# Where a graph network's first projection runs, how its edges are packed for the sort, and where its buffers lie

## The chip, the cores and the metric

The kernel runs on one core of a Trainium2 chip. A core has TensorE (PE: matrix products into the accumulator memory PSUM), VectorE (DVE), ScalarE (ACT), GpSimd (POOL) and SyncE (SP, which here only issues DMAs). The metric is the device time of one execution in microseconds; lower is better.

## The reference

1250 nodes with 768 features pass two residual layers over one list of 20,000 edges (source, destination, relation). What matters here is the first:

```python
h = maximum(layernorm(x), 0)
h = (h @ W1.T).reshape(n, 8, 128)            # first projection: 8 heads of 128
a_src = einsum('nhc,hc->nh', h, att_src)     # two scores per node and head
a_dst = einsum('nhc,hc->nh', h, att_dst)
e = leaky_relu(a_src[src] + a_dst[dst], 0.2)
m = segment_max(e, dst)                      # per destination and head
ex = exp(e - m[dst])
alpha = ex / (segment_sum(ex, dst)[dst] + eps)
out = segment_sum(alpha[:, :, None] * h[src], dst)
```

A second attention layer with one head of 768 follows, the residual sum, a second layer norm, a relational convolution (34 weight matrices, chosen by the edge's relation) and a graph convolution.

## The kernel before

Nodes lie in ten tiles of 128 (`NT`), edges in 160 columns of 125 (`EC`). The program is a row of blocks; inside a block each engine has a queue of its own, written out by hand, and waits on semaphores. A block begins on all engines when the last engine has left the one before it. Nothing is reordered, so an instruction that waits holds up everything behind it on its engine.

**First block (lines 357 to 617).** Two things share it. *The sort* puts every edge into a slot of its destination's bucket. VectorE counts the buckets, TensorE turns the totals into prefix sums (line 579), and VectorE makes of them each edge's tile and place. Then each of the 160 columns is moved: VectorE builds one-hot matrices (lines 492, 494, 496) and TensorE multiplies them, so that each edge's values land in its slot of PSUM (`place_columns`, line 573). Since the one-hots are 16-bit, an edge's values are cut into three: the low byte of the source (`e_low`), relation and middle bits (`e_rel`), and destination with the top bits (`e_dst`), the last made by ScalarE out of the second with a ratio (line 389). A ring of 12 columns (`RING_E`) decouples the engines. *The projection* takes W1, turned in 48 pieces (line 588), with 16 score columns folded out of the attention vectors behind it (line 594). For each node tile ScalarE normalises (`relu`), TensorE turns it (line 565), ScalarE moves it out (line 400), and TensorE multiplies by 512 + 512 + 16 columns (line 610). VectorE copies the result out of PSUM (lines 529, 531). 48 columns of the sort go ahead of the tiles, the other 112 between them. At the end VectorE unpacks the slots (lines 535 to 556).

**Second block.** Edge slots are counted into `C` (destination by source, and by relation), which is turned into `CT`. `C` was blanked by GpSimd in the first block. From `C` a 16-bit `mask` is made.

**Third block, maxima and heads (lines 857 to 1015).** VectorE takes, for 8 heads and 10 tiles, a masked row maximum (line 939). GpSimd gathers slots. ScalarE runs a loop of 95 turns (`REL_TILES // 2`) over the message table: where a pair of message tiles isn't in use, it fills the two with any finite numbers (line 908), in the other turns it only counts. When the maxima are there, TensorE turns them (line 1005), SyncE writes and reloads them as rows, and the loop over heads begins.

**Fourth block** projects for the second layer. **Fifth block (lines 1187 to 1296)** is the second attention: scores and exponentials on ScalarE and VectorE, then for each tile TensorE's products (line 1296, four results of 2 banks each in PSUM), VectorE's residual and layer norm (lines 1271 to 1282), ScalarE's row into one of two buffers (line 1232), SyncE's store of it (line 1204). ScalarE waits with row j for the store of row j - 2. **The last blocks** are the two convolutions (line 1493 for its messages, line 1613 for the sum over edges).

Of the kernel before, what the change touches and what calls it, by code (L numbers as in the profile page):

```python
# [6 lines left out]
P = 128  # L7
NODES = 1250
DIM = 768
# [40 lines left out]
def gnn_kernel(nc, x, src, dst, etype, W1, as1, ad1, b1, W2, as2, ad2, b2,  # L50
# [29 lines left out]
    with top:  # L80
# [25 lines left out]
        region_h = keep("region_h", [P, NT * HEADS * HCOLS])  # L106
# [17 lines left out]
        x_sb = region_x[:, :].rearrange("p (j i) -> p j i", i=DIM)  # L124
        x2 = x_sb
        mask = region_x[:, 0:NT * NP // 2].bitcast(bf16).rearrange("p (j s) -> p j s", s=NP)
        hA = region_h[:, :].rearrange("p (j h c) -> p j h c", h=HEADS, c=HCOLS)
# [165 lines left out]
        counting = ExitStack()  # L293
        C = holder(counting)("C", [P, NT, CC])
        s_c0 = sem("counts_blank")
        early = CT[:, :, :].rearrange("p j s -> p (j s)")
        with ExitStack() as st:
            sb = holder(st)
            w1 = region_h[:, 0:HEADS * DIM].rearrange("p (h i) -> p h i", i=DIM)
            W1T, H0T = KD * (HID + 2 * HEADS), 2 * KD * P  # L300
            w1T = early[:, 0:W1T].rearrange("p (k c) -> p k c", k=KD)
            h0T = early[:, W1T:W1T + H0T].rearrange("p (u k n) -> p u k n", u=2, k=KD)
            hot = early[:, W1T + H0T:W1T + H0T + NT * EC].rearrange("p (b c) -> p b c", b=NT)
            run = early[:, W1T + H0T + NT * EC:W1T + H0T + 2 * NT * EC].rearrange("p (b c) -> p b c", b=NT)
            attc = sb("attc", [P, HEADS, 2])
# [4 lines left out]
            rows_sb = sb("rows_sb", [80, 2, P])  # L310
# [7 lines left out]
            e_low = sb("e_low", [P, EC])  # L318
            e_rel = sb("e_rel", [P, EC])
            e_dst = sb("e_dst", [P, EC])  # L320
            e_ratio = sb("e_ratio", [P, EC])
# [7 lines left out]
            RING_AT = W1T + H0T  # L329
            IN_AT = RING_AT + RING_E * 3 * P // 2  # L330
            CMP_AT = IN_AT + RING_E * DST_TILES // 2
            hot_place = early[:, RING_AT:IN_AT].bitcast(bf16).rearrange("p (u f s) -> p u f s", u=RING_E, f=3)
            hot_in = early[:, IN_AT:CMP_AT].bitcast(bf16).rearrange("p (u s) -> p u s", u=RING_E)
            cmps = early[:, CMP_AT:CMP_AT + GROUPS * NT].rearrange("p (g t) -> p g t", t=NT)
            si = sb("sorted_i", [P, 3, DST_TILES], i32)
            real = sb("real", [P, DST_TILES])
            sflat_f = sb("sorted_flat", [P, DST_TILES])
# [6 lines left out]
            s_col, s_colr, s_colu = (sem(n) for n in ("column_hot", "column_ratio", "column_used"))  # L344
            pj = Projection("w1", KD, [512, 512, 2 * HEADS])

            def columns(j):
                each = (EC - FIRST) // NT
                extra = (EC - FIRST) % NT
                at = FIRST + j * each + min(j, extra)  # L350
                return range(at, at + each + (1 if j < extra else 0))

            LEAD = (range(0, 16), range(16, 32), range(32, FIRST))
            F_LOW, F_MIX, F_DST = 0, 1, 2
            placed = (PS[:, 5, 0:DST_TILES], PS[:, 5, DST_TILES:2 * DST_TILES], PS[:, 6, 0:DST_TILES])

            with nc.Block() as block:
                @block.sync
                def _(sp):
# [3 lines left out]
                    with nc.allow_non_contiguous_dma(reason="attention vectors as columns"):  # L363
                        sp.dma_start(attc[:, :, 0], as1.rearrange("h c -> c h")).then_inc(s_att, 16)
                        sp.dma_start(attc[:, :, 1], ad1.rearrange("h c -> c h")).then_inc(s_att, 16)
# [3 lines left out]
                    sp.wait_ge(s_rows, 2)  # L369
                    for c in range(2):  # L370
                        sp.dma_start(uv_rows[80 * c:80 * c + 80, :], rows_sb[:, c, :]).then_inc(s_moved, 16)
                    all_moved(sp, 2)

                @block.gpsimd
                def _(pool):
# [1372 lines left out]
```

## Time and profile before

| | |
|---|---|
| median of 3 runs | 2689.73 us (2689.68 to 2690.38) |
| the profiled execution | 2689.82 us, span 2688.0 us |
| TensorE busy | 2291.7 us (85%) |
| VectorE busy | 1501.8 us (56%) |
| ScalarE busy | 785.8 us (29%) |
| GpSimd busy | 811.2 us (30%) |
| first block ends on VectorE | 244.78 us, the second begins at 245.15 |
| maxima and heads begin | 440.56 us |

The profile is one execution. A timeline row has start, duration, engine, line, operation, what it writes and reads, and in brackets how long the engine had been idle and what released it. A busy TensorE is not one at its peak: an fp32 product runs in two passes, and each pass is an instruction of its own in the counts.

### The profile page before, as it was taken

The numbers are of one execution on the slowest core, as the hardware profiler recorded it, in microseconds if no ns is written. First come the engines' busy times: TensorE is split into PE (matmuls) and PEld (weight loads), VectorE is DVE, ScalarE is ACT, GpSimd is POOL, SyncE is SP. The second block draws the span as 40 slices with busy tenths as digits, with TensorE's granted clock in tenths as the row PEclk, the third lists the DMA queues.
The fourth block names the chain that finished last, engine by engine and source line by source line (L and its number), as shares of the span: only waits on it lengthen the run. The fifth ranks groups of instructions, "written<-read, shape, count | busy, mean of one in ns | idle before, by whom it ended". The sixth has DMA issues, their size and how long they took to land. (4 is left out here: it accounts for less than half of the span.)

```text
span 2688.0 us, 47751 instructions
## 1 busy us (share of the span) xinstructions
PE 2291.7 (85%) x14329; PEld 1820.2 (68%) x14374; DVE 1501.8 (56%) x2290; ACT 785.8 (29%) x1152; POOL 811.2 (30%) x821
## 2 busy tenths in 40 slices
PE   5998992027786992987999999999999997999999
PEld 4565662027775661556888888888888885555778
DVE  8756998989996375423444444444444442343322
ACT  2434761037774113102223222232222321000110
POOL 1000003877772735000222212222122223777000
PEclk8999996569998896998999999999999998999999
DMA  3000001821222105004455655556555555989012
GB/s 108 1 1 2 0 0 35 319 87 59 59 59 83 40 25 191 24 35 170 147 196 179 223 180 202 197 179 224 181 200 198 178 191 202 319 290 312 14 57 79
DMA packets 137255, 352.66 MB, mean 131 GB/s; under 512 B 28798, under 2 KB 52483, under 8 KB 137065
## 3 DMA queue, kind: packets, MB, share of 16 engines
q1 hardware_dynamic: 72728, 149.90, 16.2%
q0 software_dynamic: 37104, 127.23, 14.3%
q10 hardware_dynamic: 27360, 74.72, 7.0%
q8 instruction: 36, 0.59, 0.1%
q14 instruction: 27, 0.21, 0.0%
HBM read 257.02 MB, written 94.77 MB: 131 GB/s over the span
## 5 line engine op out<-in xcount | busy, mean ns | idle before, releaser
L1493 PE MATMUL PS<-whi,ghi 128*128 (+1 forms) x1752 | 470.4, 350 | 0.0
L1493 PE MATMUL PS<-whi,glo 128*128 (+1 forms) x1752 | 450.2, 338 | 0.0
L1493 PE MATMUL PS<-wlo,ghi 128*128 (+1 forms) x1752 | 449.9, 338 | 0.0
L168 POOL DMA_INDIRECT slot_of<-slot_table,slot_at x176 | 213.1, 1211 | 482.7 <-issue 482.7
L1377 ACT CAST ghi<-PS 128x768 fp32r<-128x768 f32 x147 | 117.7, 801 | 752.1 <-issue 359.6
L1493 PEld LDWEIGHTS PS<-wlo,ghi 128*128 128x128 f32 x1752 | 271.3, 189 | 43.8
L1493 PEld LDWEIGHTS PS<-whi,glo 128*128 128x128 f32 x1752 | 265.4, 188 | 40.9
L1493 PEld LDWEIGHTS PS<-whi,ghi 128*128 128x128 f32 x1752 | 268.1, 189 | 30.9
L1423 DVE TENSOR_TENSOR glo<-PS,ghi 128x768 fp32r<-128x768 f32 x147 | 140.8, 958 | 259.4 <-ACT ghi L1377 259.4
L1436 DVE COPY mo<-PS 128x768 f32<-128x768 f32 x136 | 130.0, 956 | 240.4 <-PE PS L1493 240.4
L1015 PE MATMUL PS<-region_h,tt 128*128 x1600 | 207.4, 290 | 63.6 <-DVE tt L988 63.6
L168 POOL DMA_INDIRECT weight<-inv_count,weight_at x176 | 205.3, 1166 | 151.5 <-issue 151.5
L1015 PEld LDWEIGHTS PS<-region_h,tt 128*128 128x128 f32 x1600 | 196.4, 203 | 74.7 <-issue 74.7
L1351 POOL CAST gidx<-rtab 128x1 int32 (+1 forms) x137 | 49.3, 360 | 645.7 <-PE PS L1479 645.7
L1613 PE MATMUL PS<-mg,hotd 128*128 128x512 f32 x704 | 229.6, 489 | 16.9 <-DMA mg<-msg_dram,slot_of 15.5
L1613 PEld LDWEIGHTS PS<-mg,hotd 128*128 128x128 f32 x704 | 134.5, 191 | 111.9 <-issue 87.0
L1559 POOL DMA_INDIRECT mg<-msg_dram,slot_of x176 | 169.6, 964 | 86.0 <-PE PS L1613 46.9
L1429 DVE TENSOR_TENSOR wlo<-wraw,whi 128x1536 f32 (+1 forms) x102 | 173.3, 1754 | 37.2 <-ACT whi L1382 37.2
L1354 POOL DMA_INDIRECT gx<-h_dram,gidx x137 | 155.0, 1131 | 111.2 <-POOL gidx L1351 107.7
L1296 PE MATMUL PS<-region_h,pr 128*128 128x512 f32 (+1 forms) x400 | 133.8, 493 | 28.2 <-DVE pr L1262 28.2
L1382 ACT CAST whi<-wraw 128x1536 f32 (+1 forms) x102 | 144.1, 1478 | 12.4 <-issue 12.4
L1479 PE MATMUL PS<-ident,gx 128*128 128x128 f32 x882 | 121.5, 274 | 21.2 <-DMA gx<-h_dram 15.5
(287 smaller groups left out, 3281.9 us busy)
## 6 DMA issues: line engine op xcount, KB each, us to landing
wraw<-in_L_gnn_W_rel_dram SPq DMA_DIRECT2D x34, 2304.0 KB
msg_dram<-mo ACTq DMA_DIRECT2D x136, 384.0 KB, 2.3
msg_dram<-region_h ACTq DMA_DIRECT2D x54, 384.0 KB, 5.9
rows_v<-uv_rows SPq DMA_DIRECT2D x16, 640.0 KB, 5.6
region_x<-in_x_dram SPq DMA_DIRECT2D x2, 3456.0 KB
ct_dram<-CT SPq DMA_DIRECT2D x1, 6400.0 KB
region_h<-ct_dram SPq DMA_DIRECT2D x10, 640.0 KB, 5.0
rows_m<-m_rows SPq DMA_DIRECT2D x8, 640.0 KB, 7.0
```

The lines of the kernel that those rows point to most:

```text
L168: pool.indirect_dma_start(result[:, t:t + 1], None, table, bass.IndirectOffsetOnAxis(index[:, t:t + 1], 0)).then_inc(done[c % 2], 16)
L1015: last = nc.tensor.matmul(PS[:, 4 * g + j // 3, (j % 3) * HCOLS:(j % 3 + 1) * HCOLS], tt[:, k % SLOTS, j * P:(j + 1) * P], hA[:, k, ds(h, ...
L1296: last = nc.tensor.matmul(banks(2 * (j % 4), 1024)[:, a:a + w], pr[:, k, j * P:(j + 1) * P], hB[:, k, a:a + w], start=(k == 0), stop=(k == ...
L1354: pool.indirect_dma_start(gx[:, u, :], None, h_dram, bass.IndirectOffsetOnAxis(gidx[:, u, :], 0)).then_inc(s_gx[u], 16)
L1382: nc.scalar.copy(whi[:, slot, k:k + 2, :].rearrange("p o k n -> p (o k n)"), wraw[:, k:k + 2, :].rearrange("p k n -> p (k n)")).then_inc(s ...
L1423: v.tensor_tensor(glo[:, u, :, :].rearrange("p k n -> p (k n)"), banks(6 * u, DIM), ghi[:, u, :, :].rearrange("p k n -> p (k n)").bitcast( ...
L1429: last = v.tensor_tensor(wlo[:, slot, k:k + 2, :].rearrange("p o k n -> p (o k n)"), wraw[:, k:k + 2, :].rearrange("p k n -> p (k n)"), wh ...
L1436: v.tensor_copy(mo[:, u, :], banks(2 + 2 * u, DIM)).then_inc(s_mo, 1)
L1479: last = nc.tensor.transpose(banks(6 * u, DIM)[:, k * P:(k + 1) * P], gx[:, u, k * P:(k + 1) * P], ident[:, :])
L1493: last = nc.tensor.matmul(banks(2 + 2 * u, DIM)[:, a:a + w], g[:, u, k, :], w_[:, slot, k, a:a + w].rearrange("p o n -> p (o n)"), start=( ...
L1559: pool.indirect_dma_start(mg[:, u, :], None, msg_dram, bass.IndirectOffsetOnAxis(slot_of[:, t:t + 1], 0)).then_inc(s_mg[u], 16)
L1613: last = nc.tensor.matmul(banks(2 * g, DIM)[:, a:a + w], hotd[:, u, :], mg[:, u, a:a + w], start=(q == 0), stop=(q == GT - 1))
```

## The change

The score columns leave the wide projection: the attention vectors, laid on a block diagonal, are multiplied with W1 (line 576 of the new kernel), and the scores of all tiles come from 18 products with 16 rows (line 595). The wide product itself is moved into the third block, where ScalarE copies it out of PSUM. All ten turned tiles (`h0T`) and the turned W1 are kept until then. In the sort an edge's source, relation and destination place become one integer below 2^24, which is moved as one fp32 value by one fp32 product. `C` is blanked by ScalarE, the attention vectors come by GpSimd's queue, the fill of unused message tiles stands on SyncE in the fifth block, and many buffers are laid into three shared regions.

```diff
-        region_h = keep("region_h", [P, NT * HEADS * HCOLS])
+        region_h = keep("region_h", [P, NT * CC])
+        h0T = region_x[:, :].rearrange("p (j k n) -> p j k n", j=NT, k=KD)
+        region_p = holder(counts_life)("region_p", [P, NT * NP])
+        mask = region_p[:, 0:UPPER].bitcast(bf16).rearrange("p (j s) -> p j s", s=NP)
+        w1T = region_p[:, UPPER:UPPER + KD * HID].rearrange("p (k c) -> p k c", k=KD)
...
 # first block, GpSimd
-                    pool.memset(C[:, :, :].rearrange("p j c -> p (j c)"), 0.0).then_inc(s_c0, 1)
+                        pool.dma_start(diagonal[:, 0::2 * HEADS + 2], as1.rearrange("h c -> c h")).then_inc(s_att, 16)
+                        pool.dma_start(diagonal[:, 1::2 * HEADS + 2], ad1.rearrange("h c -> c h")).then_inc(s_att, 16)
...
 # first block, ScalarE
-                    dst_parts(LEAD[0])
+                    act.wait_ge(s_ones, 1)
+                    blank = region_h[:, :]
+                    for u in range(2):
+                        nc.scalar.activation(blank[:, u * (NT * CC // 2):(u + 1) * (NT * CC // 2)],
+                                             ones[:, 0:1].to_broadcast([P, NT * CC // 2]), ACT.Copy, scale=0.0).then_inc(s_c0, 1)
...
+                    act.wait_ge(s_foldd, 1)
+                    nc.scalar.copy(fold, banks(2, DIM)[:2 * HEADS, :]).then_inc(s_foldr, 1)
+                    act.wait_ge(s_foldt, 1)
+                    nc.scalar.copy(w1A[:, :, :].rearrange("p k c -> p (k c)"), banks(4, KD * 2 * HEADS)).then_inc(s_fold, 1)
                     act.wait_ge(s_mv, 1)
                     nc.scalar.activation(rstd[:, :], mv[:, :, 1], ACT.Sqrt, bias=eps_ln[:, :]).then_inc(s_sqrt, 1)
...
 # first block, VectorE
-                            v.tensor_scalar(hot_place[:EP, c % RING_E, F_MIX, :], iota16[:EP, 0:P], e_place[:EP, c:c + 1],
-                                            e_rel[:EP, c:c + 1], ALU.is_equal, ALU.mult)
-                            v.tensor_scalar(hot_place[:EP, c % RING_E, F_LOW, :], iota16[:EP, 0:P], e_place[:EP, c:c + 1],
-                                            e_low[:EP, c:c + 1], ALU.is_equal, ALU.mult)
+                            v.tensor_scalar(hot_place[:EP, c % RING_E, :], iota16[:EP, 0:P], e_place[:EP, c:c + 1],
+                                            e_word[:EP, c:c + 1], ALU.is_equal, ALU.mult)
                             v.tensor_scalar(hot_in[:EP, c % RING_E, :], iota16[:EP, 0:DST_TILES], e_tile[:EP, c:c + 1], None,
                                             ALU.is_equal).then_inc(s_col, 1)
...
-                        dve.wait_ge(pj.multiplied, j + 1)
-                        v.tensor_copy(hA[:, j, :, 0:HEAD_DIM],
-                                      banks(2, HID).rearrange("p (h c) -> p h c", h=HEADS))
-                        v.tensor_copy(uv[:, :, j], banks(2, HID + 2 * HEADS)[:, HID:]).then_inc(pj.taken, 1)
+                    hot_columns(TAIL)
...
 # third block, ScalarE and TensorE
+                    for j in range(NT):
+                        act.wait_ge(s_val, j + 1)
+                        nc.scalar.copy(hA[:, j, :, 0:HEAD_DIM],
+                                       banks(2 * (j % 2), HID).rearrange("p (h c) -> p h c", h=HEADS)).then_inc(s_valt, 1)
...
+                    for j in range(NT):
+                        if j >= 2:
+                            pe.wait_ge(s_valt, j - 1)
+                        for k in range(KD):
+                            for at in (0, 512):
+                                last = nc.tensor.matmul(banks(2 * (j % 2), HID)[:, at:at + 512], h0T[:, j, k, :],
+                                                        w1T[:, k, at:at + 512], start=(k == 0), stop=(k == KD - 1))
...
 # fifth block, SyncE, behind the loads of x
+                    used = sp.value_load(n_rel_tiles[0:1, 0:1], min_val=1, max_val=REL_TILES)
+                    with sp.Fori(0, REL_TILES // 2) as i:
+                        with sp.If(i * 2 >= used):
+                            for u in range(2):
+                                sp.dma_start(fill[ds(i * 2 + u, 1), :, :].rearrange("o p n -> (o p) n"),
+                                             CT[:, 0, 0:DIM]).then_inc(s_fill, 16)
+                        with sp.If(i * 2 < used):
+                            sp.sem_inc(s_fill, 32)
                     sp.wait_ge(s_cto, 16)
                     for j in range(NT):
                         sp.wait_ge(s_hb, j + 1)
                         sp.dma_start(h_dram[j * P:(j + 1) * P, :], hR[j % 2]).then_inc(s_hs[j % 2], 16)
```

TensorE's queue at the start of the first block, before (`region_h` holds W1, `CT` the rings and turned tiles, `region_x` x):

```order
L579 MATMUL PS<-tot,tri 125x10
L580 MATMUL PS<-tot,ones 128x10
L588 MATMUL PS<-ident,region_h 128x128 x48
L594 MATMUL PS<-attc,region_h 128x2 x48
L573 MATMUL PS<-CT 128x208 x144
L565 MATMUL PS<-ident,region_x 128x128 x12
L610 MATMUL PS<-CT 128x512 x2
L610 MATMUL PS<-CT 128x16
```

The same place in the changed kernel (`region_p` holds W1, `CT` the rings and x):

```order
L565 MATMUL PS<-ident,region_p 128x128 x48
L569 MATMUL PS<-tot,tri 125x10
L570 MATMUL PS<-tot,ones 128x10
L554 MATMUL PS<-CT 128x208 x16
L576 MATMUL PS<-region_p,attc 16x512
L576 MATMUL PS<-region_p,attc 16x256
```

The prefix sums (`tot`) stand behind W1's turns; the placing of columns begins ahead of the fold, with one product a column and not three.

The end of TensorE's first block, changed kernel (`region_x` holds the turned tiles, `region_p` the folded scores):

```order
L554 MATMUL PS<-CT 128x208 x8
L547 MATMUL PS<-ident,CT 128x128 x6
L554 MATMUL PS<-CT 128x208 x8
L595 MATMUL PS<-region_x,region_p 16x512 x12
L595 MATMUL PS<-region_x,region_p 16x256 x6
L601 MATMUL PS<-ident,region_p 128x16 x10
L554 MATMUL PS<-CT 128x208 x32
```

Between two turned tiles stand eight columns and no wide product; the scores come in one piece at the end, with 32 columns behind them.

SyncE in the fifth block of the changed kernel, from the load of x on:

```order
L1195 DMA region_x<-in_x_dram 128x9x768
L1197 DMA region_x<-in_x_dram 98x768
L1199 TENSOR_LOAD n_rel_tiles
L1199 ISA x2
L1200 UNCONDITIONAL_BRANCH
L1200 ISA
L1201 COMPARE_AND_BRANCH
L1203 ISA
L1203 DMA msg_dram<-CT 128x768
L1203 ISA
L1203 DMA msg_dram<-CT 128x768
```

Ahead of the row stores, which came right behind the two loads before, there is now the loop of the fill.

## Rows read from the trace of the kernel before

**Rows 1.** Waits, up to 246 us: engine, line, releaser: total us, times, longest.
```profile
DVE region_h L529 <- PE PS L610: 61.5, 9, 7.2
```
**Rows 2.** Timeline of TensorE, one tile: start, us, engine, line, operation.
```profile
205.26 3.10 PE L573 MATMUL PS<-CT 125*128 125x208 bf16 x33
208.20 0.82 PE L565 MATMUL PS<-ident,region_x 128*128 128x128 f32 x6
208.85 11.71 PE L610 MATMUL PS<-CT 128*128 128x512 f32 x36
```
**Rows 3.** Timeline of SyncE, ScalarE and TensorE in the maxima.
```profile
440.56 97.23 SPq L862 DMA_DIRECT2D rows_v<-uv_rows  x8
...
481.32 59.38 ACTq L908 DMA_DIRECT2D msg_dram<-region_h  x54
...
569.81 0.43 PE L1005 MATMUL PS<-ident,Mz 128*80 128x128 f32 x1 [134.68 <-DVE Mz L951]
```
**Rows 4.** DMA issues up to 60 us: KB each, us to landing.
```profile
region_h<-in_L_gnn_W_dram SPq DMA_DIRECT2D x1, 3072.0 KB, 12.9
```
**Rows 5.** Timeline of the start: W1's issue and turns, prefix sums.
```profile
1.91 0.42 SPq L362 DMA_DIRECT2D region_h<-in_L_gnn_W_dram  x1
...
21.50 1.95 PE L588 MATMUL PS<-ident,region_h 128*128 128x128 f32 x8
...
25.06 0.17 DVE L469 TENSOR_SCALAR tiles<-PS 128x10 f32<-128x10 f32 x1
...
32.60 16.72 PE L594 MATMUL PS<-attc,region_h 128*128 128x2 f32 x96
```
**Rows 6.** Timeline: a wide copy of ScalarE, a gather of GpSimd.
```profile
421.64 2.34 ACT L691 COPY CT<-PS 128x1280 f32<-128x1280 f32 x2
...
571.97 0.95 POOL L168 DMA_INDIRECT slot_of<-slot_table,slot_at  x1 [0.30 <-issue]
```
**Rows 7.** Timeline of VectorE, the first columns.
```profile
34.56 0.31 DVE L492 TENSOR_SCALAR CT<-iota,e_place,e_rel 125x128 bf16<-125x128 int16 x1
...
35.01 0.27 DVE L496 TENSOR_SCALAR CT<-iota,e_tile 125x208 bf16<-125x208 int16 x1
35.20 0.31 DVE L492 TENSOR_SCALAR CT<-iota,e_place,e_rel 125x128 bf16<-125x128 int16 x1
```
**Rows 8.** Groups by line, last stage: busy us, mean ns, idle us before.
```profile
L1584 DVE TENSOR_SCALAR hotd<-iota,etab,weight 128x128 f32<-128x128 int16 x176 | 49.2, 346 | 6.9 <-issue 6.9
```
**Rows 9.** Timeline of TensorE in the heads, one step.
```profile
700.56 2.49 PE L1015 MATMUL PS<-region_h,tt 128*128 x20 [0.37 <-DVE tt L988]
```
**Rows 10.** Timeline: statistics, ScalarE's table, group tables.
```profile
53.21 9.29 DVE L503 BATCH_NORM_STATS2 stats<-region_x 128x6 f32<-128x384 f32 x20
54.28 1.28 ACT L412 ACT_TABLE_LOAD   x1
...
83.74 0.69 DVE L516 TENSOR_TENSOR CT<-base,iota 128x520 f32<-128x520 f32 x1
...
85.82 0.14 DVE L522 CAST n_groups<-off 1x1 int32<-1x1 f32 x1
```
**Rows 11.** Timeline of VectorE: unpacking, and the next block's first row.
```profile
238.07 0.38 DVE L535 CAST sorted_i<-PS 128x208 int32<-128x208 f32 x1 [1.63 <-PE PS L573]
...
245.15 0.20 DVE L697 MEMSET zero<- 128x170 uint32 x1 [0.38 <-PEq L357]
```
**Rows 12.** Timeline of the fifth block: SyncE, and VectorE released by TensorE.
```profile
1045.71 0.67 SPq L1200 DMA_DIRECT2D region_x<-in_x_dram  x1
...
1099.00 0.34 SPq L1204 DMA_DIRECT2D h_dram<-row_a  x1
...
1163.62 0.16 DVE L1271 TENSOR_SCALAR rden<-PS 128x1 f32<-128x1 f32 x1 [9.46 <-PE PS L1296]
```
**Rows 13.** Windows, TensorE: stretch: us, busy, granted clock, DMA share, GB/s.
```profile
66.00:70.00 4.00, 4.00 (x21) 0.50 0.02 4
1070.00:1085.00 15.00, 8.48 (x23) 1.00 0.00 1
```

## What is predicted

> **What bounds the kernel now.** I read the page's slices first (TensorE and VectorE take turns at being full), then the waits of the stage that the change empties, then that stage's timeline from its end backwards. The stage up to 245.15 us is the one to look at. VectorE waits there 61.5 us, in nine waits, for the projection [rows 1]. One node tile shows why: TensorE spends 11.71 us on the products of one tile, 3.10 us on placing edge columns, 0.82 us on turning the next tile, all in one queue, so VectorE's columns come no faster than TensorE's products go [rows 2]. From 440.56 to 569.81 us it is the other way round. VectorE runs 80 row maxima, and TensorE does nothing for 134.68 us until the maxima are ready [rows 3]. ScalarE only issues 54 stores in that time. So TensorE bounds the first stage, VectorE the third, and the change carries some 117 us of products (ten times 11.71) from the one to the other. What limits the first stage afterwards is the sum below; I place it on the clock of the profiled execution.
>
> **Start of the sort.** VectorE waits for the prefix sums of the bucket totals, which TensorE now computes behind the 48 turns of W1 and no longer ahead of them. W1's load is issued at 1.91 us and takes 12.9 us [rows 4, 5], so it is there at 14.8. The turns took from 21.50 to 32.60, 11.1 us [rows 5], of which ScalarE's table load took some 1.3 (a load of it stands in [rows 10]); it now comes early. With 1.0 us for the two small products (an estimate: four short passes and two handovers) the sums come at 25.6, where VectorE took them at 25.06 [rows 5]: 0.6 us later, though VectorE's own part of the work is ready sooner. Two things could make it later. ScalarE now blanks 13,140 elements a partition first: 1280 took about 1.2 us [rows 6], so about 12 us, done near 14, ahead of W1. And the attention columns, 2048 descriptors on GpSimd's queue: an issue of 128 takes 0.95 us [rows 6], so about 15 us and done before 25; TensorE asks for them at 43. Neither is late by these rows; if both covers fail, the start slips by up to 5 us. The first column begins at 34.56 [rows 7] plus 0.6, about 35.2.
>
> **What a column costs.** Before, VectorE issued three instructions for a column, 0.64 us from column to column: twice 0.225 and once 0.19 [rows 7]. One of the 0.225 goes. The other two now write 32-bit values. The same instruction with 32-bit output stands in the last stage: 0.346 us [rows 8] against 0.31 [rows 7], 0.04 more for 128 elements, hence 0.06 for 208. The column is then 0.225 + 0.04 + 0.19 + 0.06 = 0.51 us. From below it cannot beat 0.41 (the 16-bit pace). From above, if the 208-wide one grew in proportion to its length, it took 0.56 and not 0.27, and the column 0.74. I take 0.51, being nearest to the 0.346 row.
> The Trainium skill has a rule against this edit (VectorE: DVE Perf Modes, "The perf-mode tier table"): a tensor-scalar instruction on 16-bit data in SBUF can do four elements a cycle, on fp32 two. By it the two instructions would grow by 0.03 and 0.05 us, an estimate, and the 160 columns would be 2 us cheaper than by the row; rule and row have the same sign, and the sum keeps the row.
> TensorE gives three 16-bit products for one fp32 product in two passes. Twenty passes of 129 columns take 2.49 us [rows 9], 0.12 each, and 24 passes of 512 fill most of 11.71 [rows 2], 0.43 at most per pass after the narrow ones. A pass of 208 is therefore 0.18, a column 0.37 us. It was three times 0.094 (33 in 3.10 [rows 2]) and needed ScalarE in between. So VectorE at 0.51 sets the pace, while TensorE has 0.14 to spare.
>
> **The stage laid out again.**
> - 16 columns: 8.2, to 43.4. Layer-norm statistics: 9.3 us [rows 10] and 0.8 for their aggregates (an estimate), to 53.5. Meanwhile TensorE folds the attention vectors, 16 passes of 512 and 16 of 256: 10.3 us, hidden.
> - 16 columns: 8.2, to 61.7. Now a new chain: TensorE turns the fold, ScalarE copies it and only then loads its table (1.28 us [rows 10]) for the root that VectorE needs. I count 3.5 us, to 65.2.
> - 16 columns and the group tables (83.74 to 85.82 and the next, 2.3 [rows 10]): 75.7.
> - 80 columns beside the ten turns. TensorE has 0.82 + 8 x 0.37 = 3.8 us a tile, VectorE 4.1: to 116.5.
> - TensorE alone: the scores, 6 x 2 x (0.43 + 0.43 + 0.21) = 12.9 us, plus copies and ten small turns, 3.5: to 133. VectorE fills its ring of 12 and stops.
> - The last 32 columns, 11.8 us for TensorE: 145.2.
> - The unpacking took 238.07 to 245.15 [rows 11], 7.1; four instructions fewer make it 5.6.
>
> The counting stage then starts at 150.8 and not at 245.15: 94.4 us earlier.
>
> **What is added elsewhere.** In the third stage the products need 10 x 24 x 0.43 = 103 us, at most 117 at the old pace, and ScalarE's ten copies go beside them; VectorE's small memset of ones goes under the first row's load. From 440.56 to 569.81 there are 129 [rows 3], so nothing shows; uncovered it would cost the excess over 129. The 54 stores leave that stage. ScalarE's loop began there at about 440.56, its first store was at 481.32 and the issue took 59.38 us more [rows 3]: 40.8 us for the 68 of 95 turns that only count, 0.60 each. SyncE now does the same behind its load at 1045.71, and I take the same pace for it, and behind the stores in its queue stand the ten stores of the normalised rows, the first due at 1099.00 [rows 12]. The fill ends at 1045.71 + 0.7 + 40.8 + 59.4 = 1146.6, and the first three row stores go 47 us late. ScalarE may not overwrite its two row buffers before, so VectorE halts at the fourth tile. TensorE holds four results in PSUM and runs on to 1163.62 [rows 12]. The margin is 17 us, less some 6 for the chain to restart (an estimate: a store's landing and a row's work); I take nothing. The new places of buffers change no wait, and each instruction keeps its size; I put 0, with 3 us either way for loads at other addresses.
>
> Sum: 2689.8 - 94.4 = 2595.4, for an execution of 2689.82 (span 2688.0 and 1.8 around it), 0.1 above the median of the runs. I say 2595.
>
> **Rivals.**
> - Dear columns. With the upper bound of 0.74 us VectorE loses 0.235 x 160 = 38 us: 2633. For it: no row has a 208-wide 32-bit output from 16-bit input. Against: the 0.346 row. 17%, over 2606 to 2633.
> - Half clock. TensorE showed 0.50 of full speed, 1.2 GHz, while placing 16-bit columns at 66 to 70 us [rows 13]. If it stays there with fp32 passes, a column is 0.73 us and TensorE sets the pace: ten tiles 75 and not 41 us, fold 14 visible, scores 13, last columns 12, in all about 70: 2665; for half of the time 2630. Against: at 1070 to 1085 us fp32 passes kept TensorE busy 8.48 of 15 us at 1.00 [rows 13], and here it would be 0.37 of every 0.51. The Trainium skill (TensorE: Matmul & The Clock Gate, "The HAM clock gate") says the half clock is the default and activity lifts it. Both rows fit this; what hangs on it is the columns after the pauses for statistics and table. 8%.
> - The fill stalls the row stores. If SyncE needs 0.9 us a counting turn, the fill ends 20 us later, past the margin, and TensorE waits about 10 to 15: 2605 to 2610; at twice ScalarE's pace 30 more: 2625. 6%.
> - Slower than before. The same place, from the point where the fill ends 105 us later than I say: 11 us of margin and 94 of gain are then eaten. That is 2.15 us a counting turn, 3.6 times ScalarE's. At 2.5 it would be 2714. For it: the whole loop stands ahead of stores that the next stage needs. Against: ScalarE's pace for the same code, and a first row store that can slip 47 us without harm. 3%.
> - The move does not hide. The projection at half clock all through would take 206 us in place of 129, 77 us over: 2672. Rows 13 show 1.00 for fp32 passes that had less to do, so I count it with the 8% above.
>
> **How the numbers follow.** Forecast, 2585 to 2606: 62%. Dear columns 17%, half clock 8%, stalled stores 6%, slower 3%, quicker than 2585 (a shorter start, a column below 0.48) 4%. The range 2578 to 2637 leaves out the outer half of the half-clock case, the slower one and a little else. About 0.2%, 5 us, is what a measurement of this kernel tells from no change. Faster: 96%. Same: 1%. Slower: 3%.
>
> **What would show it.** VectorE's first column near 35 us, column to column 0.51; the unpacking begins near 145 and the counting stage near 151. TensorE's 512-wide products lie between the start of the maxima and their transposition, with an idle stretch of 10 us or more behind them. SyncE's fill ends about 101 us after its load of x, and TensorE's second-layer products run unbroken. Wrong would be: a third stage longer than 131 us, a gap in those products, or columns at 0.6 us or more.

## The result and the profile after

The changed kernel takes 2580.28 us (2578.35 to 2584.24, 4 runs), beside 2690.06 us of the kernel before (2689.68 to 2691.42, 4 runs): a ratio of 0.9597 (95% interval 0.9585 to 0.9608). That is 15 us below the 2595 that were predicted, inside the range of 2578 to 2637 by 2 us, and below the 2585 to 2606 to which the forecast gave 62%. The profiled execution took 2581.27 us, its span is 2579.5.

Where the time went, by stage, from both profiled executions (each stage from its first instruction to the next one's):

| stage | before | after | difference | predicted |
|---|---|---|---|---|
| first (sort, projection) | 245.15 | 144.10 | -101.05 | -94.4 |
| counting | 195.41 | 195.67 | +0.26 | 0 |
| maxima and heads | 407.25 | 407.70 | +0.45 | 0 |
| second-layer projection | 170.79 | 168.25 | -2.54 | 0 |
| second attention | 191.17 | 191.22 | +0.05 | 0 |
| messages of the relational convolution | 1046.09 | 1039.89 | -6.20 | 0 |
| the rest | 432.14 | 432.67 | +0.53 | 0 |

VectorE in the first stage of the changed kernel, timeline (start, duration, engine, line, operation, idle time before it and what ended that). It answers to [rows 5, 7, 10, 11]:

```profile
23.58 0.17 DVE L463 TENSOR_SCALAR tiles<-PS 128x10 f32<-128x10 f32 x1 [11.09 <-PE PS L570]
...
32.95 0.35 DVE L486 TENSOR_SCALAR CT<-iota,e_place,e_word 125x128 f32<-125x128 int16 x1
33.21 0.32 DVE L488 TENSOR_SCALAR CT<-iota,e_tile 125x208 f32<-125x208 int16 x1
33.45 0.34 DVE L486 TENSOR_SCALAR CT<-iota,e_place,e_word 125x128 f32<-125x128 int16 x1
...
40.86 9.29 DVE L495 BATCH_NORM_STATS2 stats<-CT 128x6 f32<-128x384 f32 x20
...
61.96 0.22 DVE L502 RECIPROCAL rstd<-rstd 128x10 f32<-128x10 f32 x1 [3.07 <-ACT rstd L416]
...
127.44 0.35 DVE L486 TENSOR_SCALAR CT<-iota,e_place,e_word 125x128 f32<-125x128 int16 x1 [9.57 <-PE PS L554]
138.34 0.38 DVE L521 CAST region_p<-PS 128x208 int32<-128x208 f32 x1 [0.93 <-PE PS L554]
...
144.10 0.20 DVE L682 MEMSET zero<- 128x170 uint32 x1 [0.37 <-PEq L362]
```

The nine waits for the projection [rows 1] are gone. Three longer than 3 us are left: 11.09 us for the prefix sums, 3.07 for the root of the variances, 9.57 with a full ring. From the first column to the statistics 16 columns pass in 7.91 us, 0.494 each: 0.25 for the instruction that compares and multiplies 128 elements, 0.24 for the one that only compares 208.

TensorE from one node tile to the last columns, and then in the maxima, the same view. It answers to [rows 2, 3]:

```profile
76.89 0.82 PE L547 MATMUL PS<-ident,CT 128*128 128x128 f32 x6
77.55 3.46 PE L554 MATMUL PS<-CT 125*128 125x208 f32 x16
80.84 0.82 PE L547 MATMUL PS<-ident,CT 128*128 128x128 f32 x6
...
112.55 13.06 PE L595 MATMUL PS<-region_x,region_p 128*16 128x512 f32 x36
126.07 0.79 PE L601 MATMUL PS<-ident,region_p 16*128 16x16 f32 x10 [0.45 <-ACT region_p L426]
126.78 11.52 PE L554 MATMUL PS<-CT 125*128 125x208 f32 x64
...
340.42 106.03 PE L992 MATMUL PS<-region_p,region_x 128*128 128x512 f32 x240 [5.83 <-PEq L642]
469.24 0.41 PE L997 MATMUL PS<-ident,Mz 128*80 128x128 f32 x1 [22.79 <-DVE Mz L934]
```

A tile is now 3.95 us, eight of VectorE's columns. By itself TensorE needs 0.36 us a column (32 in 11.52) and would be done in about 3.5, an estimate from these rows. In the maxima 106 us of products lie where TensorE had 134.68 of nothing, and 22.79 are still free.

SyncE in the second attention, and VectorE there. It answers to [rows 12]:

```profile
942.66 0.61 SPq L1197 DMA_DIRECT2D region_x<-in_x_dram  x1
987.40 52.12 SPq L1203 DMA_DIRECT2D msg_dram<-CT  x54
1039.98 64.51 SPq L1210 DMA_DIRECT2D h_dram<-region_h  x10
...
1045.65 0.16 DVE L1288 RECIPROCAL rstd<-rstd 128x1 f32<-128x1 f32 x1 [21.01 <-ACT rstd L1235]
...
1073.71 0.16 DVE L1278 TENSOR_SCALAR rden<-PS 128x1 f32<-128x1 f32 x1 [9.46 <-PE PS L1303]
```

The fill ends 96.9 us after the load of x, the row stores go late, and VectorE halts for 21 us. TensorE runs on, and the stage is no longer than before.

### The profile page after: what moved, and what is told of

It is laid out like the page before. It is cut to its first block and busy times, and to the rows that moved or that the text cites. A ratio compares the mean times of both kernels' runs of the same rounds, so it can differ in the third digit from the quotient of the medians.

```text
span 2579.5 us, 46806 instructions
## 1 busy us (share of the span) xinstructions
PE 2297.4 (89%) x14035; PEld 1810.5 (70%) x14080; DVE 1452.0 (56%) x2097; ACT 753.5 (29%) x1007; POOL 798.2 (31%) x823
## 3 DMA queue, kind: packets, MB, share of 16 engines
q0 software_dynamic: 37168, 127.24, 14.8%
## 5 line engine op out<-in xcount | busy, mean ns | idle before, releaser
L1501 PE MATMUL PS<-whi,ghi 128*128 (+1 forms) x1752 | 463.1, 345 | 0.0
L1444 DVE COPY region_h<-PS 128x768 f32<-128x768 f32 x136 | 130.0, 956 | 243.8 <-PE PS L1501 243.8
L1007 PE MATMUL PS<-region_h,region_x 128*128 x1600 | 207.5, 290 | 63.8 <-DVE region_x L971 63.8
L1007 PEld LDWEIGHTS PS<-region_h,region_x 128*128 128x128 f32 x1600 | 196.5, 203 | 74.9 <-issue 74.9
L1621 PE MATMUL PS<-mg,hotd 128*128 128x512 f32 x704 | 229.4, 489 | 15.5 <-DMA mg<-msg_dram,slot_of 14.1
L1362 POOL DMA_INDIRECT region_h<-h_dram,gidx x137 | 154.7, 1129 | 111.1 <-POOL gidx L1359 107.6
L1303 PE MATMUL PS<-region_h,region_p 128*128 128x512 f32 (+1 forms) x400 | 133.3, 492 | 28.3 <-DVE region_p L1269 28.3
L1487 PE MATMUL PS<-ident,region_h 128*128 128x128 f32 x882 | 121.6, 274 | 21.3 <-DMA region_h<-h_dram 15.5
```

Of the source, the lines that this page charges most:

```text
L1007: last = nc.tensor.matmul(PS[:, 4 * g + j // 3, (j % 3) * HCOLS:(j % 3 + 1) * HCOLS], tt[:, k % SLOTS, j * P:(j + 1) * P], hA[:, k, ds(h, ...
L1303: last = nc.tensor.matmul(banks(2 * (j % 4), 1024)[:, a:a + w], pr[:, k, j * P:(j + 1) * P], hB[:, k, a:a + w], start=(k == 0), stop=(k == ...
L1362: pool.indirect_dma_start(gx[:, u, :], None, h_dram, bass.IndirectOffsetOnAxis(gidx[:, u, :], 0)).then_inc(s_gx[u], 16)
L1444: v.tensor_copy(mo[:, u, :], banks(2 + 2 * u, DIM)).then_inc(s_mo, 1)
L1487: last = nc.tensor.transpose(banks(6 * u, DIM)[:, k * P:(k + 1) * P], gx[:, u, k * P:(k + 1) * P], ident[:, :])
L1501: last = nc.tensor.matmul(banks(2 + 2 * u, DIM)[:, a:a + w], g[:, u, k, :], w_[:, slot, k, a:a + w].rearrange("p o n -> p (o n)"), start=( ...
```

## Experiments

Times are medians, beside 2580.28 us of the changed kernel; stage times are from the profiles.

**1. The projection put back, the rest kept** (TensorE; VectorE copies 1024 columns out after each):

```diff
+                        for k in range(KD):
+                            for at in (0, 512):
+                                last = nc.tensor.matmul(banks(6, HID)[:, at:at + 512], h0T[:, j, k, :], ...)
                         place_columns(columns(j))
```

> The changed kernel, with the wide products done a second time where they were before: in the first stage, between two turned tiles (VectorE copies the result to a place that nobody reads; the third stage still computes what is used). So it is the change without the move. Theory 1, the gain is the move, because TensorE bounded the first stage: a tile then takes 0.8 for its turn, 10.3 for 24 passes of 512 and 2.9 to 3.3 for eight columns, 14.0 to 14.4 us and not 3.95, ten tiles 100 to 105 us more; the second block begins at 244 to 249 us and the time is 2680 to 2686 us. Rival, the gain is the shorter column (0.494 for 0.64 us on VectorE, 23 us over 160 columns, and no copies in between): then half of it at least stays, and the time is under 2650.

2679.27 us (2677.49 to 2680.21), 0.9959 of before (0.9944 to 0.9975). One tile of TensorE, timeline:

```profile
84.09 2.98 PE L556 MATMUL PS<-CT 125*128 125x208 f32 x16
86.91 0.82 PE L549 MATMUL PS<-ident,CT 128*128 128x128 f32 x6
87.57 10.47 PE L594 MATMUL PS<-region_p,region_x 128*128 128x512 f32 x24
97.87 2.98 PE L556 MATMUL PS<-CT 125*128 125x208 f32 x16
```

13.8 us from tile to tile, and the counting stage begins at 241.86, both a little below what theory 1 gave. The rival falls. That the stage is still 3.3 us shorter than before (245.15) is a balance of several terms and not the price of the shorter column. The tiles begin 12.6 us earlier than before and take 13.8 us in place of 15.2, but the scores, which were a part of the tiles, now take 14.2 us of their own behind them, with 32 columns after that.

**2. The move kept, three 16-bit parts a column again** (the column code, ScalarE's ratio and the unpacking of before):

```diff
-                            v.tensor_scalar(hot_place[:EP, c % RING_E, :], ..., e_word[:EP, c:c + 1], ...)
+                            v.tensor_scalar(hot_place[:EP, c % RING_E, F_MIX, :], ..., e_rel[:EP, c:c + 1], ...)
+                            v.tensor_scalar(hot_place[:EP, c % RING_E, F_LOW, :], ..., e_low[:EP, c:c + 1], ...)
```

> The changed kernel with each edge's values in three 16-bit parts again, as before: three instructions of VectorE, one of ScalarE and three products a column, four more instructions in the unpacking; the projection stays in the third stage. So it is the move without the one integer. Theory 1: with the products gone VectorE sets the pace, 0.64 us a column and not 0.494; 128 columns ahead of the score products cost 18.7 us, the last 20 that TensorE waits for some 1 to 3, the unpacking 1.3: 2601 to 2604 us, the second block at 165 to 168. Rival, TensorE's queue still sets the pace (three narrow products took 0.28 us a column before, one fp32 product takes 0.36 to 0.41 now): then the three parts are no slower, 2580 or less.

2608.20 us (2605.90 to 2609.54). The counting stage begins at 170.02. VectorE at either end of the first, timeline:

```profile
27.01 0.17 DVE L482 TENSOR_SCALAR tiles<-PS 128x10 f32<-128x10 f32 x1 [11.04 <-PE PS L597]
...
170.02 0.20 DVE L709 MEMSET zero<- 128x170 uint32 x1 [0.37 <-PEq L363]
```

The sums came at 27.01 and not at 23.58, as W1 landed at 17.1 us in this execution and at 13.99 in the other. Without these 3.4 it is 166.6, inside what theory 1 gave; the median is 4 us above it. In this profile the second-layer projection is 2.6 us longer too (as in 6); with W1 that covers it. Together with the first experiment: of the 101 us, the change without the integer gives 75 (78.5 with W1 as early), the change without the move 3.3, and some 19 to 23 come only when both are there. With TensorE's products gone VectorE's column is the bound, and only then is a shorter one worth its length.

**3. Why the messages became shorter.** A tile of that stage is turned, then multiplied. TensorE's turns of the kernel before, of the changed one, and below of two that are told further on, timelines:

```profile
1730.82 0.82 PE L1479 MATMUL PS<-ident,gx 128*128 128x128 f32 x6
1737.83 0.82 PE L1479 MATMUL PS<-ident,gx 128*128 128x128 f32 x6
1744.83 0.82 PE L1479 MATMUL PS<-ident,gx 128*128 128x128 f32 x6
```

```profile
1625.88 0.82 PE L1487 MATMUL PS<-ident,region_h 128*128 128x128 f32 x6
1632.78 0.82 PE L1487 MATMUL PS<-ident,region_h 128*128 128x128 f32 x6
1639.79 0.82 PE L1487 MATMUL PS<-ident,region_h 128*128 128x128 f32 x6
```

A tile takes 7.01 us in the one, 6.90 and 7.01 in turn in the other (each about half of the time), with the same products and without a wait. First two shifts of the changed kernel's buffers, by 8 words and by 6144 bytes between weights and rows:

```diff
-        region_h = keep("region_h", [P, NT * CC])
+        region_h = keep("region_h", [P, NT * CC + 8])
```

```diff
+            sb("apart", [P, 2, DIM])
             ghi = sb("ghi", [P, 2, KD, P], f32r)
```

> The message stage became 6.2 us shorter, though none of its instructions changed: four of its tiles took 28.04 us before and 27.86 now. Here the changed kernel gets 32 bytes more behind region_h, nothing else: every buffer that is opened after it begins 32 bytes further on, so that the weights and the turned rows begin at multiples of 64 bytes, as before; in the changed kernel they begin 32 bytes beside one. Theory A, it is where the buffers begin: four tiles take 28.04 us again, the time is some 6 us longer, 2586. Theory B, it is how far the turned rows lie from the weights: no change, 2580. Theory C, it is the place of the instructions in memory or chance from build to build: no change either.

> The changed kernel with an unused buffer of 6144 bytes between the low part of the weights and the turned rows in the message stage, where the gathered rows lay before. Theory A (where the buffers begin against 64 bytes): 6144 is a multiple of 64, so nothing changes, 2580 and 27.86 us for four tiles. Theory B (how far the turned rows lie from the weights): 28.04 us for four tiles again, 2586. Theory C (the instructions' place, or chance): no change.

2582.27 us (2580.50 to 2582.72) and 2583.41 (2579.40 to 2585.21); 27.80 and 27.83 us for four tiles, beside 27.83 in the changed kernel. Theories A and B fall. Next, the kernel before once more:

> The kernel before, unchanged, in another execution. Its message stage took 1046.09 us in the first profile, 28.03 for four tiles; the changed kernel and its variants took 1038.5 to 1040.6, 27.80 to 27.83, wherever their buffers lay. Theory C1, it belongs to the kernel before: 1046 again. Theory C2, it is chance from execution to execution: anything from 1038 to 1046, and then the 6 us are no part of the gain.

28.03, the stage 1046.24 us, the time 2690.24. It is the kernel, not the execution. So the buffers of this stage alone were shifted in both kernels, to where the other has them against 2048 bytes:

```diff
+        holder(wrel_life)("apart", [P, 248])
         wraw = holder(wrel_life)("wraw", [P, KD, DIM])
```

> What is open is why the message stage of the kernel before takes 28.03 us for four tiles in each execution, and the changed kernel and its variants 27.80 to 27.83. In the kernel before the weights and the turned rows all begin 384 bytes past a multiple of 2048, in the changed kernel 1440 (1472 in the run that shifted everything by 32). Here the changed kernel has 992 bytes unused ahead of the message stage's buffers, so that they begin 384 past a multiple of 2048. Theory D, the place against 2048 sets it: 28.03 and some 6 us more. Theory E, it is something else that the change touched (the rows and results that now lie in region_h, or the program itself): 27.83.

> The mirror of it: the kernel before with 1056 bytes unused ahead of the message stage's buffers, so that they begin 1440 bytes past a multiple of 2048, as in the changed kernel. Theory D: 27.83 for four tiles, the stage at 1040 and the time near 2684. Theory E: 28.03 and 1046, as in both executions of the kernel before.

One execution each: the changed kernel went to 27.63 and 2573.97 us, the kernel before to 27.87 and 2685.54. Turns of the shifted changed kernel, then of the shifted kernel before:

```profile
1625.54 0.82 PE L1488 MATMUL PS<-ident,region_h 128*128 128x128 f32 x6
1632.44 0.82 PE L1488 MATMUL PS<-ident,region_h 128*128 128x128 f32 x6
1639.35 0.82 PE L1488 MATMUL PS<-ident,region_h 128*128 128x128 f32 x6
```

```profile
1722.77 0.82 PE L1480 MATMUL PS<-ident,gx 128*128 128x128 f32 x6
1729.77 0.81 PE L1480 MATMUL PS<-ident,gx 128*128 128x128 f32 x6
1736.66 0.82 PE L1480 MATMUL PS<-ident,gx 128*128 128x128 f32 x6
```

Every tile at 6.9 in the first, one of three in the second. Theory D's rule falls, since the first went the wrong way. Theory E, that the place plays no part, falls too: nothing but the place was changed, and both paces changed. So the place of these buffers bears on how many tiles take 6.90 and how many 7.01, over 146 tiles up to 15 us. By which rule stays open, and so does whether the place alone makes the 6.2 us between the two kernels: at the same offset against 2048 bytes they took 28.03 and 27.63 in one pair, 27.87 and 27.83 in the other. Among the differences left between them, in the changed kernel the gathered rows lie in `region_h` and were not shifted with the rest.

**4. The prefix sums ahead of W1's turns** (TensorE's queue):

```diff
+                    pe.wait_ge(s_tot, 1)
+                    nc.tensor.matmul(PS[:EP, 7, 0:NT], tri[:EP, :EP], tot[:EP, 0:NT], start=True, stop=True)
+                    ...
                     pe.wait_ge(s_w1, 16)
                     for g in range(2 * KD):
```

> The changed kernel with the two small products for the prefix sums ahead of W1's 48 turns in TensorE's queue, as they stood before the change. In the changed kernel VectorE has its bucket totals at 11.5 us, has no more to do at 12.5 and waits 11.09 us, until TensorE, which waits for W1 to land at 13.99, has turned it. Theory: the start is set by the queue order alone. The sums then come at about 13, VectorE's first column at 22 and not 32.95, x has landed by then (its 3.5 MB fill the DMA engines to about 24 us), and TensorE takes the first columns up at 23, when the ring of 12 isn't full. The second block begins at 133 and not 144.1, the time is 2569, 11 us less. Rival: the statistics or the fold of the attention vectors wait for loads that came just in time; then 5 us or less are gained, and VectorE shows a wait for x or TensorE for the attention columns.

2571.70 us (2569.63 to 2572.02), ratio 0.9557 (0.9542 to 0.9571). Sums and root on VectorE, timeline:

```profile
12.78 0.17 DVE L463 TENSOR_SCALAR tiles<-PS 128x10 f32<-128x10 f32 x1 [0.23 <-PE PS L561]
51.30 0.22 DVE L502 RECIPROCAL rstd<-rstd 128x10 f32<-128x10 f32 x1 [3.07 <-ACT rstd L416]
```

The sums come 10.8 us earlier and the maxima begin 10.35 earlier (329.42 for 339.77): nothing else was in the way. The start that the change had put behind W1 was worth 10 us of the first stage; the medians differ by 8.6.

**5. The root ahead of the turned fold** on ScalarE, on top of it:

```diff
+                    act.wait_ge(s_mv, 1)
+                    nc.scalar.activation(rstd[:, :], mv[:, :, 1], ACT.Sqrt, bias=eps_ln[:, :]).then_inc(s_sqrt, 1)
                     act.wait_ge(s_foldt, 1)
```

> As the run with early sums, and ScalarE takes the root of the variances ahead of the copy of the turned fold, which nobody needs before the score products. VectorE waited 3.07 us for that root, behind TensorE's second 16 columns, the turn of the fold, the copy and the table load. Theory: the root is ready while VectorE still makes its second 16 columns, the wait goes, 3.1 us less than with early sums alone, 2566. Rival: ScalarE first has to wait for the product of the fold, which TensorE begins later beside columns; then a part of the wait stays.

2566.72 us (2566.43 to 2567.94), ratio 0.9542 (0.9527 to 0.9556). The wait of 3.07 is gone from the timeline, the maxima begin at 326.41, 3.0 earlier, as theory says. The medians differ by 5.0; what the other 2 us are is not shown. This is the fastest kernel that was timed more than once: 14 us below the changed one, 123 below the one before. Shifting its buffers as in 3 was not run.

**6. The score products spread**, on top of that:

```diff
+                        if j in (4, 8):
+                            scores(j // 4 - 1)
+                    place_columns(TAIL[:16])
+                    scores(2)
```

> As the run before, and the score products no longer stand in one piece: the first 512 nodes' after tile 4, the second 512 after tile 8, the last 226 behind half of the last 32 columns. In the changed kernel VectorE waited 9.57 us with a full ring while TensorE took 13.06 us for the scores. Theory: a piece of 5.2 us fits under the ring (12 columns at 0.494 are 5.9 us), and TensorE makes up 0.4 us a tile, as eight columns and a turn take it 3.5 of VectorE's 3.95 us; its own work of some 61 us from the first tile on then has no hole, and the stage ends 3 to 4 us earlier: 2562 to 2563. Rival: the two engines were in step, TensorE has no time to spare in a tile, and each piece pushes the columns back by what it takes: no gain.

2568.78 us (2564.03 to 2569.03), ratio 0.9541 (0.9528 to 0.9555): no different from the run before. The first stage did as theory says, the maxima begin at 323.26, 3.15 earlier. The gain was lost in the second-layer projection, 3.4 us longer. Its fold of attention vectors, first in the spread kernel, then in the changed one: a row of TensorE's timeline, and behind it a row of windows (stretch, us, busy time of PE, PEld, DVE, ACT and POOL, granted clock, DMA share, GB/s):

```profile
753.13 18.81 PE L1145 MATMUL PS<-att,region_x 128*128 128x2 f32 x96
```

```profile
754.00:772.00 18.00, 17.94 (x89) 17.85 (x88) 0.00 (x0) 0.02 (x1) 13.64 (x15) 0.53 0.02 1
```

```profile
768.38 16.53 PE L1133 MATMUL PS<-att,region_x 128*128 128x2 f32 x96
```

```profile
769.00:785.00 16.00, 15.90 (x91) 15.82 (x91) 0.00 (x0) 0.11 (x2) 12.04 (x14) 0.62 0.02 1
```

TensorE's granted clock falls from 2.4 to 1.2 GHz during the same products, by these rows about 2 us after their start in the one and about 4.5 in the other. Over all profiles that stage is 168.6 to 169.7 us (seven) or 171.6 to 173.1 (seven), measured from its load of weights to the next stage's store of `CT`. In all seven of the shorter the half clock that begins in the fold lasts 20 us, in all seven of the longer 24 or 27. Of the 2.5 us that the changed kernel gained there, 1.7 lie in the fold (17.08 before, 16.53 after) and in the first wide products behind it (12.59 and 11.47), in which the clock comes back; 0.6 lie in the load. The changed kernel and its variants stand in both groups, seven in the shorter and four in the longer. The kernel before, its repetition and its shifted form all stand in the longer, so whether the change has a part in these 2.5 us stays open. The Trainium skill (TensorE: Matmul & The Clock Gate, "The HAM clock gate") says that the monitoring behind this clock runs freely and does not begin anew with a kernel, so that the point of a change varies. These rows agree with it, but do not test it.

**7. The fill made later:** 95 counting turns more behind it.

```diff
+                    with sp.Fori(0, REL_TILES // 2) as i:
+                        with sp.If(i * 2 >= used):
+                            sp.sem_inc(s_late, 1)
+                        with sp.If(i * 2 < used):
+                            sp.sem_inc(s_late, 1)
                     sp.wait_ge(s_cto, 16)
```

> The changed kernel with a second loop of 95 turns behind the fill in SyncE's queue, in which SyncE only counts. A counting turn took 0.65 us (44.1 us for 68 turns, from the load of x to the first store), so the ten row stores come 62 us later than in the changed kernel, where the first went at 1039.98. Theory: only VectorE and ScalarE wait for the stores, and TensorE holds four results. In the changed kernel VectorE took the fifth result by 1047.3 and TensorE needed the place of it for the ninth tile at 1060.8, so 13.4 us were left; what goes beyond 13.4 shows in full: 62 - 13.4 = 48 us, 2628, with one gap of that size in TensorE's second-layer products. Rival: the stores are needed no sooner than the end of the stage, and SyncE's loop runs beside it all; then at most the last rows come late, and less than 15 us is lost.

2617.11 us (2614.75 to 2620.02), 37 more. SyncE's stores and TensorE's products, timeline:

```profile
1103.92 38.79 SPq L1215 DMA_DIRECT2D h_dram<-region_h  x10
...
983.89 93.58 PE L1308 MATMUL PS<-region_h,region_p 128*128 128x512 f32 x288 [1.30 <-DVE region_p L1274]
1109.31 28.48 PE L1308 MATMUL PS<-region_h,region_p 128*128 128x512 f32 x80 [31.84 <-DVE region_x L1285]
```

One gap, as theory says, and the rival falls; but it is 31.84 us and not 48. The stores went 60.4 us later, so the margin was 28.5. My expectation named the wrong tile: TensorE asks for the place of the fifth result when it has finished the eighth, which VectorE took at 1073.71, and not at 1060.8, one tile of 12.94 earlier. From 1047.3 to 1073.7 there are 26.4 us; the other 2 are the first store, which landed after 2.33 us here and after 4.35 in the changed kernel.

**8. Four tiles' products done twice in the third stage:**

```diff
+                        for again in range(2 if j < 4 else 1):
                             for k in range(KD):
                                 for at in (0, 512):
```

> The changed kernel with the wide products of the first four node tiles done twice over in the third stage (the second time into the same place, so what is computed stays). In the changed kernel TensorE had 106.03 us of products there and then 22.79 us of nothing, until the maxima were ready. Theory: the products are hidden as far as that hole goes; four more tiles are 42.4 us, 19.6 more than the hole, and the time is 2600, the third stage 149 to 150 us. Rival 1: products and maxima disturb each other (VectorE's row maxima get longer while TensorE is busy), then more than 19.6 is lost and the maxima end later than 129.5 us after their start. Rival 2: the hole is larger than the row says, and less is lost.

2604.46 us (2601.95 to 2608.07). TensorE, timeline:

```profile
342.89 147.31 PE L993 MATMUL PS<-region_p,region_x 128*128 128x512 f32 x336 [5.74 <-PEq L642]
491.30 0.31 PE L998 MATMUL PS<-ident,Mz 128*80 128x128 f32 x1 [1.10 <-ACT region_h L893]
```

From the start of the maxima to the store of their rows it is 149.69 us for 130.20, 19.5 longer, as theory says: the hole is what the row shows, and products and maxima don't disturb each other (a row maximum stays 1.49 us). The other 4.7 us of the median lie elsewhere; in the profile the second-layer projection took 3.4 more, as in 6.

## Why the prediction was right, and where not

- **The range held by 2 us, on the side below 2585 that was given 4%.** The reasons named for that side were a shorter start or a column below 0.48. The start was shorter, the column was not, and 8.7 of the 14.1 us by which the profile beats the layout come from two stages to which the sum gave nothing. That the range held is in part luck.
- **TensorE bounded the first stage, the products fill the hole in the third.** Shown by experiments 1 and 8. The products took 106 us, forecast 103 to 117, with 22.79 left, forecast 10 or more.
- **Start of the sort.** The step was right in kind (the sums come behind W1's turns), 2.0 us too late in size: the turns were laid out as 9.8 us from 14.8, they took some 9 from 13.99. Its row of W1 is one execution; W1 landed between 14 and 17 us in others. What the step missed is that the wait could have been spared: VectorE had nothing to do for 11.09 us (experiment 4).
- **What a column costs.** 0.494 us, forecast 0.51 inside 0.41 to 0.74. Both terms were a hundredth too dear: 0.265 and 0.25 were laid out from the row of 0.346, 0.25 and 0.24 were measured. Over the 112 columns ahead of the scores that is 1.8 us. The rival of dear columns falls. TensorE's 0.36 stands against 0.37 forecast. The estimate by the rule of the Trainium skill that was weighed there (VectorE: DVE Perf Modes, "The perf-mode tier table") comes to 0.495 us a column. The trace agrees with it.
- **The root's chain** was forecast at 3.5 us and took 3.4 (58.9 to 62.30).
- **Scores and their small turns.** 14.2 us where 12.9 + 3.5 were laid out; the products were 13.06, what lies behind them 1.2. This mis-sized term is 2.2 of the 6.7 us by which the first stage ended earlier than laid out. Another 0.4 is a slip of the sum: from 133 to 145.2 it adds 12.2 and names 11.8. The last 32 columns and the unpacking (11.5 and 5.8 for 11.8 and 5.6) stand.
- **Half clock.** TensorE's clock was 1.00 beside the ten tiles, 0.89 before them, so this rival did not come about. Windows of the changed kernel (columns as in experiment 6):

```profile
33.00:60.00 27.00, 26.41 (x102) 16.52 (x102) 25.86 (x94) 0.79 (x1) 0.00 (x0) 0.89 0.00 1
77.00:115.00 38.00, 38.00 (x205) 29.35 (x204) 38.00 (x155) 12.74 (x15) 0.00 (x0) 1.00 0.00 1
```

- **The fill costs nothing.** Right, and its length too (0.65 us a counting turn, forecast 0.60). The margin was sized wrong: 17 us less 6, where 26.4 were left. The step counted TensorE's run-on to the seventh result [rows 12] and not to the eighth. The slower rival had its mechanism right (experiment 7), and its threshold was some 15 us further off than written.
- **"The new places of buffers change no wait; I put 0, with 3 us either way."** This is the step that failed. No wait changed, but the pace of TensorE's products did: 6.2 us in the messages, outside the 3. That the place of buffers can do this is shown (experiment 3); that it is the whole of the 6.2 is not. Another 2.5 us in the second-layer projection, 1.7 of them where the clock is at half or comes back, were no part of any step.

So of the 14.1 us by which the profile beats the layout, 6.7 are small terms of the first stage, 6.2 the pace of the messages, 2.5 the second-layer projection, less 1.3 spread over the others.

## What to carry to other kernels

Where one stage has TensorE full and VectorE waiting, and another the reverse, work that is carried from one to the other costs nothing as far as the measured hole goes. What it gives back depends on what bounds the first stage next: the ten tiles' products, 105 us, gave back 98 with the short column (241.86 less 144.10) and 75 to 79 with the long one. A saving on the engine that waits shows only once the other is relieved. After such a move read the waits again: two orders in a queue (sums behind a load, a root behind a copy) cost 13 us here and took a few lines to mend. Gains of a few microseconds want the stage's own row, since the clock and the place of buffers move as much from kernel to kernel.

## What the runs showed of the hardware that was not expected

- Of two tensor-scalar instructions of VectorE from 16-bit to 32-bit, the one that compares and multiplies 128 elements a partition takes as long as the one that only compares 208: 0.25 and 0.24 us from start to start. Which of the two differences makes up for the length was not tested.
- Where the operands of TensorE's products lie in SBUF (the core's working memory) changes their pace without any wait in the trace: 6.90 or 7.01 us for a tile of 6 turns and 36 products, and shifting the buffers of that stage by about a kilobyte gave 27.63 in place of 27.83 and 27.87 in place of 28.03 for four, in one execution each.
- TensorE can be filled (15.90 of 16.00 us) with products of two columns while its granted clock falls to half.
- A turn of a loop that only counts on SyncE, with two conditions and one increment, takes 0.64 to 0.65 us.
